# The last multiplication of a layer norm moved from GpSimd to VectorE, and four broadcast loads made one

## The diff under test

In the norm behind layer 1's scan the exponential now writes into the PSUM bank in which its input stood, no longer into half of the SBUF tile `z`. The scaling, one GpSimd instruction on 128x1024 at unit 31, becomes two VectorE instructions on 128x512 at unit 30, between that unit's two scans, and they read the PSUM bank. The waits follow: the next user of `bank_b` now waits for the scaling, and `scaled` counts two for each chunk. In the expert stage the four loads of a unit, each of one head's row of weights to 32 partitions, become one load with a broadcast source for all four heads.

```diff
         z = sb("z", [P, 2, CH])
-        rstd = z[:, 0]
...
# TensorE: project_x (m == 1), the last chunk's nx.project and mean
-                        pe.wait_ge(rstd_ready, (r - 1) * 2)
+                        pe.wait_ge(scaled, (r - 1) * 2)
...
# ScalarE: deviation
                 act.wait_ge(rstd_ready, c * 2 + 3)
-                act.wait_ge(scaled, c + 1)
-                nc.scalar.activation(rstd, bank_b[:], ACT.Exp, scale=-0.5).then_inc(rstd_ready, 1)
+                nc.scalar.activation(bank_b[:], bank_b[:], ACT.Exp, scale=-0.5).then_inc(rstd_ready, 1)
...
# GpSimd
-            def scale(c):
-                pool.wait_ge(rstd_ready, c * 2 + 4)
-                pool.wait_ge(zc_ready, c * 2 + 4)
-                nc.gpsimd.tensor_tensor(xT[:, :, bass.ts(c % NCH, CH)], zc[:],
-                                        rstd.unsqueeze(1).broadcast_to([P, 2, CH]), ALU.mult).then_inc(scaled, 1)
...
-                    if q == 31:
-                        scale(c - 1)
...
# VectorE: residual, centre, scale
-                    dve.wait_ge(scaled, c + 1)
+                    dve.wait_ge(var_ready, c + 1)
...
-                    dve.wait_ge(scaled, c + 1)
+                    dve.wait_ge(scaled, (c + 1) * 2)
...
+            def scale(c):
+                dve.wait_ge(rstd_ready, c * 2 + 4)
+                for half in range(2):
+                    nc.vector.tensor_tensor(xT[:, half, bass.ts(c % NCH, CH)], zc[:, half], bank_b[:], ALU.mult
+                                            ).then_inc(scaled, 1)
...
+                    if q == 30:
+                        scale(c - 1)
                     scan(c, q, 1)
...
# expert stage, the loads' queue (SyncE): spread
-                for j in range(HPG):
-                    src = w_dram[s, q % GROUPS, j, q // GROUPS:q // GROUPS + 1, :].broadcast_to([DH, CH])
-                    sp.dma_start(w_rep[j * DH:(j + 1) * DH, q % WR], src).then_inc(w_loaded[q % WR], 16)
+                src = w_dram[s, q % GROUPS, :, q // GROUPS, :].unsqueeze(1).broadcast_to([HPG, DH, CH])
+                sp.dma_start(w_rep[:, q % WR], src).then_inc(w_loaded[q % WR], 16)
...
# expert stage, VectorE: weigh
-                dve.wait_ge(w_loaded[q % WR], (c * (NU // WR) + q // WR + 1) * HPG * 16)
+                dve.wait_ge(w_loaded[q % WR], (c * (NU // WR) + q // WR + 1) * 16)
```

More of the change, by code:

```diff
@@ L1426, in chunk @@
                             else:
-                                pe.wait_ge(rstd_ready, c * 2)
+                                pe.wait_ge(scaled, c * 2)
                             nx.project(pe, xT, q, (bank_a, bank_b)[q])
```

## What the kernel has to compute

```python
def _layernorm(x, axis=-1, eps=1e-05):
    m = jnp.mean(x, axis=axis, keepdims=True)
    v = jnp.var(x, axis=axis, keepdims=True)
    return (x - m) / jnp.sqrt(v + eps)

# _L1_attn_ref: 512 inner channels, 16 states each
def step(h, t):
    dt_t, B_t, C_t, u_t = t
    dA = jnp.exp(dt_t[:, :, None] * A)
    h = dA * h + (dt_t * u_t)[:, :, None] * B_t[:, None, :]
    y_t = jnp.einsum('bdn,bn->bd', h, C_t)
    return (h, y_t)

# _L1_ffn_ref: 8 heads of 32 numbers, 16 experts, the best 2 for each head
hmid = jax.nn.gelu(jnp.einsum('td,edi->tei', t, W1) + b1, approximate=False)
eo = jnp.einsum('tei,eio->teo', hmid, W2) + b2
sel = jnp.take_along_axis(eo, topi[:, :, None], axis=1)
comb = (sel * topw[:, :, None]).sum(axis=1)

x = _layernorm(x + _L1_attn_ref(x, ...), axis=-1)
x = _layernorm(x + _L1_ffn_ref(x, ...), axis=-1)
```

## Baseline

| | |
|---|---|
| time, median of 3 runs | 3300.03 us (3298.53 to 3303.79) |
| the profiled execution: its time, its span | 3298.53 us, 3296.7 us |
| TensorE matmul (PE), busy | 2993.9 us, 91% |
| VectorE (DVE), busy | 2643.8 us, 80% |
| GpSimd (POOL), busy | 2244.3 us, 68% |
| ScalarE (ACT), busy | 2229.1 us, 68% |
| GpSimd's scaling, in layer 1's scan | 8 times, from 1727.8 to 2557.3 us |
| the broadcast loads of the expert stage | 1024, 64.0 KB each, 2.1 us to landing, from 2574.7 us on |

### Its profile

How to read it: one execution, slowest core, us unless ns; L and a number is a source line. 1 busy time by engine, 2 the same in 40 slices (tenths; PEclk the granted TensorE clock), 3 DMA queues, 4 the chain that set the end, 5 groups by cost and what they waited for, 6 DMA issues and landing times. The chain is left out here.

```text
span 3296.7 us, 40141 instructions
## 1 busy us (share of the span) xinstructions
PE 2993.9 (91%) x11488; PEld 1709.5 (52%) x11488; DVE 2643.8 (80%) x3505; ACT 2229.1 (68%) x3409; POOL 2244.3 (68%) x1623
## 2 busy tenths in 40 slices
PE   3589999999999999999889999999988899999998
PEld 1156666666666676778434434434433344444443
DVE  5989989998989899555899999999999545555543
ACT  2457676776767676666565666666665788888887
POOL 3578888888878788777477767777786444444444
PEclk7689999999999999999999999999999999999999
DMA  3034444444444444455222222222221333333332
GB/s 99 13 91 133 128 125 131 120 128 127 127 123 131 123 125 121 136 149 158 85 71 71 73 70 73 72 69 74 90 71 64 94 99 102 104 104 103 104 107 82
DMA packets 214983, 335.49 MB, mean 102 GB/s; under 512 B 36739, under 2 KB 72740, under 8 KB 214380
## 3 DMA queue, kind: packets, MB, share of 16 engines
q1 hardware_dynamic: 214764, 332.93, 35.2%
HBM read 325.69 MB, written 7.09 MB: 101 GB/s over the span
## 5 line engine op out<-in xcount | busy, mean ns | idle before, releaser
L1702 POOL TENSOR_TENSOR c_hc<-c_h,c_c_rep 128x1024 f32<-128x1024 f32 x256 | 604.2, 2361 | 251.1 <-DVE c_h L1746 184.9
L1746 DVE TENSOR_TENSOR_SCAN c_h<-c_decay,c_carry,c_v_ps 128x512 f32<-128x512 f32 x512 | 653.1, 1346 | 1.1 <-issue 1.1
L1581 ACT ACTIVATE c_decay<-c_dt,c_a_cols 128x512 f32<-128x512 f32 x512 | 363.8, 722 | 332.6 <-DVE c_h L1746 331.2
L2210 POOL TENSOR_TENSOR d_acc<-d_acc,d_prod 128x512 f32<-128x512 f32 x240 | 310.1, 1310 | 400.8 <-DVE d_prod L2278 400.7
L2170 ACT ACTIVATE d_hmid<-d_up,n_b 128x1024 f32<-128x1024 f32 x512 | 532.1, 1118 | 73.3 <-PE d_up L2072 73.1
L1398 PE MATMUL c_y_ps<-c_hc,ident 128*128 128x512 f32 x1024 | 497.8, 609 | 47.0 <-POOL c_hc L1702 37.5
L687 POOL TENSOR_TENSOR ab_inner_low<-ab_inner,ab_inner_high 128x512 fp32r<-128x512 f32 x264 | 341.7, 1294 | 242.5 <-ACT ab_inner_high L570 241.2
L559 ACT ACTIVATE ab_gate_ps<-ab_gate_ps,ab_raw_d 128x512 f32<-128x512 f32 x264 | 174.6, 661 | 431.0 <-PE ab_gate_ps L414 430.8
L669 POOL TENSOR_TENSOR ab_hc<-ab_h,ab_c_rep 128x512 f32<-128x512 f32 x256 | 331.6, 1295 | 84.8 <-DVE ab_h L740 65.1
L2278 DVE SCALAR_TENSOR_TENSOR d_prod<-d_ring,n_b,d_w_rep 128x512 f32<-128x512 f32 x240 | 180.0, 751 | 229.8 <-PE d_ring L2082 210.3
L1736 DVE TENSOR_TENSOR c_v_ps<-c_dtu,c_b_ps 128x512 f32<-128x512 f32 x512 | 345.3, 761 | 3.2 <-PE c_b_ps L1389 3.1
(11 more groups left out here) (312 smaller groups left out, 6405.1 us busy)
## 6 DMA issues: line engine op xcount, KB each, us to landing
ab_raw_gu<-in_b_experts SPq DMA_DIRECT2D x264, 256.0 KB, 3.4
ab_w_rep<-ab_w_scratch SPq DMA_DIRECT2D x264, 256.0 KB, 3.6
c_c_rep<-c_c_scratch SPq DMA_DIRECT2D x256, 256.0 KB, 3.1
d_w_rep<-d_w_scratch SPq DMA_DIRECT2D x1024, 64.0 KB, 2.1
ab_raw_d<-in_b_experts SPq DMA_DIRECT2D x264, 129.0 KB, 2.1
ab_raw_x<-in_xT SPq DMA_DIRECT2D x32, 256.0 KB, 4.7
out<-xT SPq DMA_DIRECT2D x8, 512.0 KB, 2.9
xT<-in_xT SPq DMA_DIRECT2D x1, 3072.0 KB, 12.9
```

What stands on the lines that cost most here:

```text
L1581: nc.scalar.activation(decay[:, i % DEC, :], dt[:, s, m, :], ACT.Exp, scale=a_cols[:, n * NM + m:n * NM + m + 1]).then_inc(decay_ready, 1)
L1702: nc.gpsimd.tensor_tensor(hc[:, q % HC], h[:, q % HR], c_rep[:, q % BC].unsqueeze(1).broadcast_to([P, PAIR, CH]), ALU.mult).then_inc(hc_re ...
L1746: nc.vector.tensor_tensor_scan(out=h[:, q % HR, m, :], data0=decay[:, i % DEC, :], data1=v_ps[m][:], initial=carry[:, i:i + 1], op0=ALU.mu ...
L2210: nc.gpsimd.tensor_tensor(acc[:, s, g, :], acc[:, s, g, :], prod[:, q % PR, :], ALU.add).then_inc(add_ready, 1)
```

## Forecast, written ahead of the run

VectorE was taken to pace the scan stage and to wait for TensorE's matmuls in the expert stage. 3300 + 9.6 for the scan's half, 0 for the loads, gave 3309.6 us; predicted 3309.5 us, range 3300 to 3315.

## On the chip

New time over old: 1.0092, so slower.

The changed kernel takes 3329.59 us (3328.45 to 3333.05, median of 4 runs) against 3299.28 us before: the ratio is 1.0092, 95% interval 1.008 to 1.0104. It is 30 us slower, where about 10 us had been forecast.

The account below looks back on a forecast made before the run.

Parts of the forecast that it names:

- the joining of the four loads: Expert stage: four 64 KB loads become one of 256 KB; claimed 0, give or take 3 us.
- the loads move the same bytes: Expert stage: one 256 KB load carries the same bytes as four of 64 KB; part of the 0 us claim.
- the queue ran ahead: Expert stage: the load queue waits 163.4 us for free buffers, VectorE for TensorE, not loads; part of the 0.
- strongest case for the other side: Expert stage: 768 fewer load issues shorten each of eight chunks by 2.5 us, giving 3290 us; chance of over 0.2% faster 0.07.
- The forecast for the two multiplications: Scan stage: two 128x512 multiplications on VectorE at 0.60 us each, 1.20 us per chunk, 9.6 us over eight chunks.
- without a new wait: Scan stage: the exponential ends over 3 us before unit 30 begins its scans, so no wait is added.
- returns nothing: Scan stage: GpSimd gives up one 2.36 us multiplication per chunk, which nothing waits for, so no time comes back.

## Review

### Why the prediction was wrong

The prediction was 3309.5 us; 3329.59 us was measured, 30 us above before. It foresaw the direction, and missed two thirds of the loss.

**The main cause: the single load of the expert stage is carried by 4 of the 16 DMA engines.** A unit of that stage is one expert for a group of four heads, and its weights are 256 KB in SBUF. The change writes the load's source as 4 x 32 x 512. Loads in that form brought a unit's 256 KB every 2.68 us in the last chunk, where a unit took 2.23 us before, at a mean DMA share of 0.26. With this half of the change alone the kernel took 3321.93 us, 21.9 us more than before. With the load's size, count and destination kept, but its source written with 128 outermost (one head's row of weights for all four heads), it took 3305.71 us. With four small loads as before, each source merely cut as 4 x 8 x 512, it took 3333.29 us; there the queue's longer issues, 2.58 us for a unit's four, can have a part in it. With one load and 2 outermost a unit took 5.35 us, the share was 0.13 and the kernel took 4002.11 us; with 8 it took 3308.47 us. Among the runs with one load only the source differs, and the time goes with its outermost dimension. The trace does not name the engine of a packet; that it is 4 of 16, and 2 of 16, is read from the shares, from the rates, 97 and 49 GB/s, and from the packets in flight: from 3215 to 3265 us it was 4 for 82% of the time in the changed kernel and 2 for 91% with 2 outermost, where before it went up to 16.

This is a rule of the Trainium skill. "DMA: Bandwidth & Descriptors", in the section "Why a DMA increments its semaphore by 16 and not by 1", says that a transfer is split over the largest number of engines, up to 16, that divides the slowest dimension of both of its access patterns, and the section "Rules for kernel authors" warns of an outermost dimension under 16, a leading broadcast among them. The runs with 2, 4, 8 and 128 agree with it, with unit times of 5.35 and 2.68 us at 2 and 4 and no wait at 8 and 128.

**The step that failed: the prediction put the joining of the four loads at nothing, "0 for this half, give or take 3 us".** It rested on two readings of the trace before. The first was that the loads move the same bytes. They do, but the rate at which they move belongs to the form of the transfer, and I took it over unchanged from four transfers of another form. The second was that the queue ran ahead, since it waited 163.4 of 600 us for free buffers. That slack was measured at the old rate. 256 KB per 2.68 us is 98 GB/s, and the last chunk had asked for 256 KB per 2.23 us, 118 GB/s. A ring of 8 buffers delays the shortage, it doesn't cure it. What the runs showed in place of the 0 is 21.9 us, and in the traces the expert stage is 24.0 us longer with the change. The damage came in two places. From the first load to ScalarE's last copy of a next chunk's weights (at 3180.7 us before and 3197.2 us after), 606.0 us became 617.2 us: 11.2 us over most of the first seven chunks, where other work of TensorE stretches a unit. There the weights' store also took 12.1 us to land in place of 2.2, and the loads behind wait for it; how the 11.2 us divide between that and the slower rate is not shown. The rest, from that copy to the end, went from 116.0 to 128.8 us: 12.8 us in the last chunk and the few units ahead of it.

**The prediction's strongest case for the other side fell as well.** It was that 768 load issues fewer would relieve something unnamed and give 20 us back. With one load whose source has 128 outermost the issues are as few as in the change, and the kernel took 3305.71 us, against 3306.55 us with all 1024 loads and the same norm. The saved issues return nothing that these runs can see.

**The norm's half: unit price and waits right, the sum too high.** The forecast for the two multiplications that move to VectorE was 1.20 us of VectorE for each of eight chunks, 9.6 us, without a new wait. The trace after shows 1.18 us and no wait; with only this half, the loads put back as they were, the kernel took 3306.55 us, 6.6 us more (3.6 to 9.9 us by its interval). A term of the other sign was missing: that GpSimd's multiplication, given up, "returns nothing" was wrong at the end of the stage. There the scaling on GpSimd had pushed another GpSimd multiplication over a VectorE multiplication that reads two SBUF tiles, which took 2.71 us. With the scaling gone it took 0.69 us. 9.4 - 2.0 = 7.4 us, which lies in the interval. The Trainium skill has this in "SBUF — State Buffer", section "SBUF: two separate sides": VectorE instructions with two SBUF inputs and GpSimd instructions that read SBUF share a port, and one holds the other off for a whole instruction. The trace agrees, as the row with 2.71 us ends 0.55 us behind the GpSimd instruction that it overlaps.

### What to carry to other kernels

Before joining several DMAs into one, look at the outermost dimension of both access patterns, not only at the bytes or the number of issues: a source that begins with a group dimension of 4, or a broadcast dimension of 2, ran here at a fraction of the rate (the destination's was never varied). Slack of a load queue is slack at its present rate, so divide the bytes by the rate that the new form gives and compare that with the shortest unit of the stage, which often is in the last chunk. A low mean DMA share together with waits for DMA was the sign of few busy engines here.

### What the runs showed of the hardware that I had not expected

- A DMA whose source has 4 outermost moved 97 GB/s at a share of 0.26, one with 2 outermost 49 GB/s at 0.13, while sources with 8 or 128 outermost kept up with a demand of 106 GB/s. Packets in flight were 4 for 82% of the time and 2 for 91%.
- Transfers of another form behind the slow ones in the same queue land later: output stores of 512 KB, which the change doesn't touch, went from 2.9 to 10.2 us to landing, and the weights' stores from 2.2 to 12.1 us.
- The issue of the changed kernel's load took 0.50 us at the shortest and 2.55 us in the median, and with 2 outermost 5.22 us, beside 2.68 and 5.35 us for a unit: in a queue of such loads that runs full, the issue takes about as long as the transfer.
- A VectorE multiplication of two SBUF tiles of 128x512 took 2.71 us beside a GpSimd multiplication and 0.69 us without one: 2.71 us in the kernel before and in that with the loads' part alone, 0.69 us in the changed kernel and in that with the norm's part alone.
